# Emptying the count matrix's banks in pairs on ScalarE

## The edit

ScalarE now works on bucket 0 alone and then on the pairs (1, 2), (3, 4) and so on, which lie in neighbouring banks. For each pair it waits for both stores of the banks' last use, and for the end of the second bucket; one instruction copies both banks, one clears both, and each raises its semaphore by two. The ends of the even buckets are gathered once ahead of the stage, and eight of them are loaded into registers at a time, where before it was seven and six of every 13 buckets. TensorE, VectorE and SyncE run the same instructions as before in this stage.

```diff
--- before.py
+++ after.py
@@ -480,6 +480,7 @@
         at_chunk, at_group = (part(wide2, HITS // 2 * k, HITS // 2).bitcast(i16) for k in range(2))
         opened = part(wide2, HITS, HITS).bitcast(i32)
         ends_row = part(wide2, 2 * HITS + 512, BUCKETS).bitcast(i32)[0:1, :]
+        even_ends = part(wide2, 2 * HITS + 512 + BUCKETS, BUCKETS // 2 + 1).bitcast(i32)[0:1, :]
         steps = part(arena, 0, GROUPS * P // 2).bitcast(bf16)[0:SPAN, :].rearrange("p (g m) -> p g m", g=GROUPS)
         compares = [part(arena, 1024 + THIRD // 2 * k, THIRD // 2).bitcast(bf16)[0:SPAN, :] for k in range(3)]
         pair_cmp = part(arena, 3840, 512).bitcast(bf16)[0:TILES, 0:PAIRS + SLOTS]
@@ -613,6 +614,7 @@
 
         run([("sync", lambda e, _: e.dma_start(ends_row, hit_ends.rearrange("d g -> (d g)").unsqueeze(0)), 16),
              ("vector", lambda e, _: e.memset(ends_row[:, BUCKETS - 1:BUCKETS], HITS + AHEAD), 1),
+             ("vector", lambda e, _: e.tensor_copy(even_ends, ends_row[:, 0:BUCKETS:2]), 1),
              ("vector", lambda e, _: e.tensor_copy(psum[:, 7, 0:P + 1], iota[:, :]), 1),
              ("sync", weights_loaded, 1)])
 
@@ -1007,17 +1009,21 @@
 
                 @block.scalar
                 def _(e):
-                    for b in range(BUCKETS):
-                        k, g = (b + 1) % BANKS, b % GROUPS
-                        if g in (0, 7):
+                    for j in range(BUCKETS // 2 + 1):
+                        if j % 8 == 0:
+                            n_ends = min(8, BUCKETS // 2 + 1 - j)
                             _, end = nc.values_load_multi_w_load_instructions(
-                                ends_row[:, b:b + (7, GROUPS - 7)[g == 7]], engines=(ENG.Activation,), min_val=1, max_val=HITS + AHEAD,
+                                even_ends[:, j:j + n_ends], engines=(ENG.Activation,), min_val=1, max_val=HITS + AHEAD,
                                 skip_runtime_bounds_check_because=reason)
-                        e.wait_ge(s_stored[k], 16 * (b // BANKS) + 16)
-                        e.wait_ge(s_used, at_least_zero(end[g % 7]))
-                        e.copy(stage[:, k, :], psum[:, k, :]).then_inc(s_staged, 1)
-                        e.wait_ge(s_staged, b + 1)
-                        e.copy(psum[:, k, :], blank[:, :]).then_inc(s_clear, 1)
+                        buckets = [b for b in (2 * j - 1, 2 * j) if b >= 0]
+                        for b in buckets:
+                            e.wait_ge(s_stored[(b + 1) % BANKS], 16 * (b // BANKS) + 16)
+                        e.wait_ge(s_used, at_least_zero(end[j % 8]))
+                        k = (buckets[0] + 1) % BANKS
+                        banks = slice(k, k + len(buckets))
+                        e.copy(stage[:, banks, :], psum[:, banks, :]).then_inc(s_staged, len(buckets))
+                        e.wait_ge(s_staged, 2 * j + 1)
+                        e.copy(psum[:, banks, :], blank[:, :].unsqueeze(1).broadcast_to([P, len(buckets), 512])).then_inc(s_clear, len(buckets))
 
             return (Baton(s_turn, CHUNK_BLOCKS), Baton(s_turned, CHUNK_BLOCKS), Baton(s_found, BLOCKS),
                     [Baton(s_stored[k], stored[k]) for k in range(BANKS)])
```

## The computation

```python
edge_index = jnp.stack([src, dst])
h = jnp.maximum(_layernorm(x, axis=-1), 0.0)
x = x + _L0_gnn_ref(h, edge_index, ...)   # agg = segment_sum(x[src], dst)
...
x = x + _L1_gnn_ref(h, edge_index, ...)   # attention over the same edges
...
x = x + _L2_gnn_ref(h, edge_index, ...)   # three mean aggregations
...
x = x + _L3_gnn_ref(h, edge_index, edge_attr_64, ...)
```

## The kernel as it stood

| | before |
|---|---|
| median of three runs | 7929.53 us |
| profiled execution | 7936.03 us |
| its span | 7934.3 us |
| ScalarE copy of a bank, L1018 | x637, 370.3 us, 581 ns each, idle before it 274.4 us |
| ScalarE clear of a bank, L1020 | x637, 375.6 us, 590 ns each, idle before it 20.2 us |
| first and last start of the copy | 2329.3 and 3287.5 us |
| SyncE's store of a bucket | x637, 256 KB each (64 KB for the last group) |

### Profiler output for the unedited kernel

One profiled execution on the slowest core, in us unless ns is written; L12 is line 12 of the kernel. 1 busy time (PEld: TensorE's weight loads), 2 busy tenths in 40 slices (PEclk: granted clock), 3 DMA queues, 4 the chain that ended last, 5 costly groups with the idle time before them and its releaser, 6 DMA issues. The chain is left out here.

```text
span 7934.3 us, 125951 instructions
## 1 busy us (share of the span) xinstructions
PE 5757.7 (73%) x34171; PEld 3893.1 (49%) x34171; DVE 5795.9 (73%) x14393; ACT 2885.3 (36%) x6377; POOL 2816.0 (35%) x2821
## 2 busy tenths in 40 slices
PE   4777777787756676677730388858999977777779
PEld 4455555555532222222220277754445566666669
DVE  6888888888869898776669899982112267777779
ACT  0222222222237788445420188850000023333322
POOL 0577777777751260000000000000000066666655
PEclk9666666656569999899965699979999999999989
DMA  3233333333347666499949566636777777777777
GB/s 111 86 103 103 103 103 103 103 103 103 103 93 174 170 179 179 141 359 416 350 193 422 230 215 214 213 104 231 240 256 251 237 188 196 200 200 197 200 152 230
DMA packets 1025358, 1498.35 MB, mean 189 GB/s; under 512 B 110297, under 2 KB 701678, under 8 KB 1011260
## 3 DMA queue, kind: packets, MB, share of 16 engines
q1 hardware_dynamic: 764484, 1183.12, 45.9%
q0 software_dynamic: 85536, 167.71, 8.1%
q10 hardware_dynamic: 174682, 139.54, 6.3%
HBM read 1070.80 MB, written 419.13 MB: 188 GB/s over the span
## 5 line engine op out<-in xcount | busy, mean ns | idle before, releaser
L798 POOL DMA_INDIRECT bucketed<-arena,wide x1563 | 1544.5, 988 | 728.6 <-issue 712.8
L2258 PE MATMUL psum<-wide,arena 128*128 x4160 | 807.8, 335 | 308.7 <-DVE arena L2309 303.7
L2171 POOL DMA_INDIRECT arena<-table,src_i x832 | 816.6, 982 | 461.0 <-PE psum L2272 284.4
L2258 PEld LDWEIGHTS psum<-wide,arena 128*128 128x128 f32 x4160 | 655.9, 206 | 449.8 <-issue 386.4
L993 PE MATMUL psum<-arena 128*128 128x512 bf16 x2304 | 654.4, 413 | 290.7 <-DVE arena L938 218.0
L2099 POOL DMA_DIRECT2D table<-wide x13 | 9.6, 737 | 2405.5 <-DVE wide L1998 2405.5
L686 PE MATMUL psum<-w_edge,arena 128*128 128x256 f32 x1568 | 855.9, 645 | 0.0
L2309 DVE TENSOR_SCALAR arena<-wide,tile_first 128x128 f32 x2080 | 535.4, 305 | 305.2 <-ACT psum L2210 154.3
L1749 PE MATMUL psum<-sums,arena 128*128 128x129 f32 x4802 | 602.6, 281 | 156.5 <-DVE arena L1739 156.5
L691 PE MATMUL psum<-arena 128*128 128x49 bf16 x1568 | 353.5, 225 | 456.6 <-ACT wide L715 389.7
L938 DVE TENSOR_SCALAR arena<-sums 128x512 bf16<-128x512 int16 x2304 | 671.7, 367 | 0.0
(11 more groups left out here) (499 smaller groups left out, 12213.0 us busy)
## 6 DMA issues: line engine op xcount, KB each, us to landing
arena<-halved SPq DMA_DIRECT2D x441, 384.0 KB, 3.8
arena<-adjacency SPq DMA_DIRECT2D x98, 1568.0 KB, 7.8
adjacency<-wide SPq DMA_DIRECT2D x588, 256.0 KB
arena<-adjacency SPq DMA_DIRECT2D x196, 640.0 KB, 3.9
arena<-adjacency SPq DMA_DIRECT2D x111, 768.0 KB, 7.9
halved<-arena SPq DMA_DIRECT2D x147, 384.0 KB, 7.8
wide<-bucketed ACTq DMA_DIRECT2D x208, 256.0 KB
arena<-bucketed SPq DMA_DIRECT2D x416, 128.0 KB
```

What stands on the lines that cost most here:

```text
L798: e.indirect_dma_start(bucketed, bass.IndirectOffsetOnAxis(ap=places[k][0:size, c:c + 1], axis=0), rows[k][0:size, c, :], None).then_inc(s ...
L2171: e.indirect_dma_start(ring[:, k, c, :], None, table, bass.IndirectOffsetOnAxis(ap=src_i[:, chunk:chunk + 1], axis=0)).then_inc(s_got[k], 16)
L2258: e.matmul(flat[:, ds((chunk & 3) * 512 + 2048, P)], lhsT=hot[:, i % 8, :], rhs=table_in[:, ds(tile * P, P)], start=False, stop=True, skip ...
```

## On the chip

Change in run time: +2.0%.

The changed kernel takes 8084.01 us (median of 4, 8077.02 to 8094.13) against 7929.67 us: 154 us slower, a ratio of 1.0195 (95% interval 1.0179 to 1.0212).

A forecast was written before the change was run, and what follows sets the result against it. No engine alone was taken to fill the 960 us count matrix build. ScalarE's 2.06 us, about 0.8 us handover and held-back matmuls, and 0.3 us TensorE loads gave 3.1 to 3.2 us a pair against 3.0: 7975 us (7900 to 8060).

The forecast's parts named there:

- a round trip between TensorE and ScalarE: Count matrix build: TensorE runs only two buckets past a pair, so nearly every pair makes both engines wait; some 45 us more.
- the length of a pair: Count matrix build: time for two buckets emptied together, 3.1 to 3.2 us against 3.0, so the stage takes about 1010 us.
- handovers and held-back matmuls: Each pair in the count matrix build: handover, matmuls held back by the group of four, handover back; about 0.8 us.
- TensorE's register loads: Each pair in the count matrix build: TensorE's own loads, which seem to stand in a 1.53 us gap; about 0.3 us.
- ScalarE's part: Each pair in the count matrix build: ScalarE's copy and clear of two buckets, falling from 2.3 to 2.06 us.
- ScalarE's loads: Count matrix build: 98 register loads become 40, some 60 of up to 1.7 us go; about 100 us leave ScalarE.
- The wide instructions: ScalarE in the count matrix build: one instruction over 1024 columns costs about 1.01 us in place of 2 x 0.58.
- Held-back hits: Count matrix build: the group of four that touches the next bucket is held back too; within about 0.8 us a pair.
- The way to the other side: Count matrix build: ScalarE's loads stretched it, so it falls to VectorE's pace, about 900 us; 7870 us; chance of faster 0.25.

The follow-up runs named there:

- the late start alone: The changed kernel, but each bank of a pair copied and cleared by its own instruction and given back by itself; 7995.27 us.
- the late release alone: The kernel before, but an odd bucket's clear raises nothing and that of the even one after it raises the semaphore by two; 7999.78 us.

## Review

### Why the prediction was wrong

The direction was right: forecast was 7975 us (7900 to 8060), slower; measured were 8084.01 us. The mechanism, a round trip between TensorE and ScalarE that emptying in pairs brings on, is what the runs show. Its size was out by more than three times, 154 us against 45, and the measured time lies outside the range.

**Main cause.** ScalarE starts on a pair only when its second bucket is complete, and TensorE gets both banks back only after that, so of four banks only two can take work while a pair is emptied. The diff alone shows this much; the numbers show what it costs. TensorE's idle time ahead of its 2304 matmuls rose from 290.7 to 385.9 us and ScalarE's ahead of its copies from 274.4 to 495.8 us, each waiting for the other. Of the 155 us, 95.2 us are this idle time of TensorE; the other 59.8 us are matmuls that ran longer at a lower granted clock. With one-bank instructions as before, the late start alone (with the ends of eight pairs loaded at a time) cost 68 us (7995.27 against 7927.41), the late release alone 72 us (7999.78), and both together 205 us (8134.93 against 7930.28), more than the change itself.

**The step that failed: the length of a pair.** The forecast was 3.1 to 3.2 us a pair, from 2.06 us of ScalarE, 0.8 us for handovers and held-back matmuls, and 0.3 us for TensorE's register loads. It measured 3.51 us (1115.5 us / 318). ScalarE's part was nearly right: from the start of a copy to the end of its clear it is 2.12 us (2703.14 to 2705.26 in the timeline). Its idle time per pair, the sum's 0.8 and 0.3 us, was forecast as 1.1 us and is 1.40 us (495.8 us less the 50.6 us ahead of the very first copy, over 318). Together that is 3.52, within 0.01 of the 3.51. Three things were left out or too small there:

- *The matmuls slow down.* The sum took 0.27 us for every matmul. In 2330 to 3280 us the granted clock is 0.86 where it was 0.93. A burst of eight takes 2.11 us at full clock and 3.59 us at half. At full clock a matmul adds 262 ns before and 261 ns after, but 544 of the 2304 ran at half clock where 259 did. The matmul line's busy time grew by 59.8 us by this, 0.19 us a pair, the largest single piece of the missing 0.35 us if all of it stood in series with ScalarE. The Trainium skill, "TensorE: Matmul & The Clock Gate", section "A second HAM failure mode: psum-queue depth-cycling", says that small idle gaps between groups of matmuls while PSUM banks are cycled make the clock swing between half and full rate. The traces agree in part. Among kernels with one wait per group of four hits, the clock is 0.93 at 290.7 us of idle time (before), 0.90 at 336.6 (late release), 0.91 at 338.8 (late start), 0.86 at 385.9 (the change) and 0.84 at 412.3 (both delays with narrow instructions). But it was 0.90 at 286.6 us where 13 ends were loaded at a time. With a wait per hit it was 0.93 at 221.7 us without pairs and 0.89 at 281.9 us with them. So it is shown that the lower clock made the matmuls longer, and not shown that the idle time lowered the clock.
- *ScalarE's loads stay.* The forecast let about 100 us of loads leave ScalarE and put what stayed at nothing in the length of a pair. Idle time ahead of copies behind a load was 139.6 us for 97 loads and is 81.8 us for 39 (without the very first), so 58 us left. A load of eight leaves 2.10 us idle on average, against 1.30 us ahead of the other copies. Spread over the pairs the difference is an estimated 0.10 us a pair (39 times 0.80 us, over 318).
- *TensorE's loads and the interplay.* The sum gave TensorE's register loads 0.3 us a pair. The gaps at which they stand are 200.6 us, 0.63 us a pair; how much of that ScalarE's work hides was not measured. The sum was also made of mean lengths, while two delays that cost 68 and 72 us alone cost 205 us together. That slack in the ring absorbs either delay but not both would explain this, and is not shown.

**The wide instructions.** Their gain was forecast right (about 1.01 us each; 1011 and 1015 ns measured) and it reached the end: the same order of waits with one-bank instructions was 43 us slower by the ratios, 51 us by the medians. The Trainium skill, "ScalarE: Activation LUTs", section "What ACT_TABLE_LOAD costs", gives 0.833 ns for each further column of an ACTIVATE; the copies of these traces, 581 ns at 512 columns and 1012 ns at 1024, give 0.84 ns. So the saving is only the fixed part of one instruction in two, 150 ns for a copy (2 x 581 - 1012).

**Held-back hits.** These are hits of a pair that TensorE holds back because the last hit of their group of four needs a bank that isn't clear. The forecast put them into the 0.8 us. They have a part, but not the main one: with a wait for each hit in place of one for each group of four, pairs still cost about 102 us (8070.55 against 7969.02) of 154.

**The way to the other side** (7870 us) supposed that TensorE is seldom held by a clear and that ScalarE's register loads stretched the stage. Waits that a clear ended were 54.5 of 958 us before and are 155.7 us after, so after the change the premise no longer held. With 49 loads of 13 registers in place of 98 smaller ones the old kernel got no faster (7941.71 against 7927.41), though ScalarE's idle time behind loads fell by 27 us.

### What to carry to other kernels

Before handling ring slots in pairs to save fixed costs, write down when the first slot of a pair would have been started and given back alone: both are lost slack, and here they cost more together (205 us) than the sum of each alone (68 and 72 us). Here two wide instructions saved 0.23 us of ScalarE a pair (2.25 us busy for two buckets before, 713.60 us for 1271 instructions; 2.02 us after, 569.19 us for 564), and the late start and release they force cost 205 us over the stage. In this ring of four slots one side was busy 70% of the stage (TensorE, 663.52 of 950 us) and the other 75% (ScalarE, 713.60), and handling it in twos lost time. Test the release alone first, as it is an edit of a few lines.

### What the runs showed of the hardware that was not expected

- Loading ends into ScalarE's registers is paid neither by the load alone nor by the register alone. Median idle time ahead of the copy behind a load was 1.42 us for seven registers, 1.68 us for six, 2.69 us for 13, and 2.08 us for eight in the changed kernel. Halving the number of loads at the same number of registers took 27 us from this idle time (139.6 to 112.6 us) and nothing from the kernel's.
- A wait ahead of each 512-column matmul in place of one ahead of each four took 46 ns a matmul (654.4 to 760.9 us of busy time for 2304) at the same granted clock of 0.93.
- In this stage a matmul added 262 ns of busy time at a granted clock of 1.00 and 438 ns at 0.50 before the change, 261 and 450 ns after it.
- In one execution with as much idle time as before (286.6 against 290.7 us), with 13 ends loaded at a time, the mean granted clock of the stage was 0.90 and not 0.93, and the matmul line was busy 19.4 us longer. The cause is not known.
